# Inverse denominators spread on ScalarE and turned ahead of the values, with rank products, rotary multiply, bias and small products moved

## The edit

- In `attention` ScalarE copies the inverse denominators (128 x 4) into a tile `spread` (128 x 256), and TensorE turns that by two 128 x 128 transposes, ahead of the values of the same unit; the four matmuls of before are gone. `PV_done` now follows the values.
- VectorE's rotary (cosine) multiply of a step now stands ahead of the multiply by the inverses.
- The rank products are done two steps earlier, in the step of the gate product, in other columns of the bank, and the sends of rows start two steps earlier.
- In steps without a chunk of the next row the small products stand behind the values.
- `start` stores xn itself, with no bias; GpSimd adds the bias in `attention`, row by row.
- In `gates_and_first` the masked copies `gt_own` are made by ScalarE, in four pieces between the chunks, and TensorE's products of them stand three chunks later.

```diff
 start, gpsimd:
-            pool.wait_ge(m.weights_loaded, 16 * len(list(weight_loads(m, a))))
+            pool.wait_ge(s["zeroed"], 1)
             for b in range(TURNS):
-                pool.wait_ge(s["xn_ready"], NB * (b + 1))
-                if b >= 2:
-                    pool.wait_ge(s["biased_out"], 16 * b)
-                nc.gpsimd.tensor_tensor(m.xb[:, b % 2, :, :], m.xs[:, b % 2, :, :], bc(m.projb[:, None, :], [P, NB, D]), ALU.add).then_inc(s["biased"], 1)
...
+                pool.wait_ge(s["xn_ready"], NB * b + 1)
 start, sync:
+                sp.wait_ge(s["xn_ready"], NB * (b + 1))
+                sp.dma_start(a["xn"][:, b * NB * D:(b + 1) * NB * D], m.xs[:, b % 2, :, :].rearrange("p t d -> p (t d)")).then_inc(s[f"xn_out_{b % 2}"], 16)
                 sp.wait_ge(s["xT_ready"], b + 1)
 start, vector, centred:
-                    dve.wait_ge(s["biased"], b - 1)
+                    dve.wait_ge(s[f"xn_out_{b % 2}"], 16 * (b // 2))
 gates_and_first, vector (between first(3) and first(4)):
-                nc.vector.tensor_tensor(m.gt_own[:], bc(m.gt[:].rearrange("p (a h) -> p a h", h=4)[:, :, None, :], [P, NT * 4, NC, 4]),
-                                        bc(m.chunk[:, None, :, None], [P, NT * 4, NC, 4]), ALU.mult).then_inc(s["own_ready"], 1)
 gates_and_first, tensor:
-                for k in range(3, 6):
+                for k in range(3, 9):
                     products(k)
-                pe.wait_ge(s["own_ready"], 1)
+                pe.wait_ge(s["own_ready"], NC)
 gates_and_first, scalar:
+                def own(c):
+
+                    act.activation(m.gt_own[:, :, c, :], m.gt[:].rearrange("p (a h) -> p a h", h=NC), ACT.Copy, scale=m.chunk[:, c:c + 1]).then_inc(s["own_ready"], 1)
...
+                act.wait_ge(s["g_ready"], 1)
+                for c in range(NC):
+                    own(c)
+                    raw(3 + c)
+                for k in range(3 + NC, NP):
                     raw(k)
 attention, counts:
-        q, k = divmod(st - 14, 4)
+        q, k = divmod(st - 12, 4)
 attention, tensor, values:
-                        pe.wait_ge(s["rinv_ready"], u + 1)
+                        mm.then_inc(s["PV_done"], 1)
+
+                    def inverses(u):
+
+                        pe.wait_ge(s["spread_ready"], u + 1)
+                        if u >= 1:
+                            pe.wait_ge(s["yT_ready"], u)
                         for j in range(2):
-                            for half in range(2):
-                                n = 2 * half + j
-                                mm = pe.matmul(m.ps[DH * half:DH * half + DH, YP, (2 + j) * P:(3 + j) * P],
-                                               bc(m.rden[:, u % 2, n:n + 1], [P, DH]), m.ident[:], start=True, stop=True)
-                        mm.then_inc(s["PV_done"], 1)
+                            pe.transpose(m.ps[:, YP, (2 + j) * P:(3 + j) * P], m.spread[:, u % 2, j, :, :].rearrange("p h r -> p (h r)"), m.ident[:])
...
                         if prep_step(st) is not None:
                             prepare(prep_step(st))
-                        small_products(st)
+                            small_products(st)
                         if 1 <= st <= U:
+                            inverses(st - 1)
                             values(st - 1)
+                        if prep_step(st) is None:
+                            small_products(st)
 attention, vector:
+                        if counted is not None:
+                            count(counted)
+                        if prep_step(st) is not None:
+                            prepare_cos(nc, m, dve, s, prep_step(st), PREP_BANK, (1 + prep_step(st) // NP) % 2)
                         if 1 <= st <= U:
...
                             nc.vector.tensor_tensor(y, m.ps[:, YP, W:2 * W].rearrange("p (j i) -> p j i", j=2), y, ALU.mult).then_inc(s["yT_ready"], 1)
-                        if prep_step(st) is not None:
-                            prepare_cos(nc, m, dve, s, prep_step(st), PREP_BANK, (1 + prep_step(st) // NP) % 2)
 attention, scalar (new, called at step st for unit st, between the small copies and the exponentials):
+                    def spread(u):
+                        act.wait_ge(s["rinv_ready"], u + 1)
+                        if u >= 2:
+                            act.wait_ge(s["PV_done"], u - 1)
+                        nc.scalar.copy(m.spread[:, u % 2, :, :, :], bc(m.rden[:, u % 2, :].rearrange("p (h j) -> p j h", j=2)[:, :, :, None], [P, 2, 2, DH])).then_inc(s["spread_ready"], 1)
```

More of the change, by code:

```diff
@@ L457, in _ @@
                 nc.vector.tensor_scalar(m.gt[:], a1, 1.0 / 16.0, None, ALU.mult).then_inc(s["g_ready"], 1)
-                for k in range(4):
-                    first(k)
-                dve.wait_ge(s["g_ready"], 1)
-                nc.vector.tensor_tensor(m.gt_own[:], bc(m.gt[:].rearrange("p (a h) -> p a h", h=4)[:, :, None, :], [P, NT * 4, NC, 4]),
-                                        bc(m.chunk[:, None, :, None], [P, NT * 4, NC, 4]), ALU.mult).then_inc(s["own_ready"], 1)
-                for k in range(4, 7):
+                for k in range(5):
                     first(k)
@@ L467, in _ @@
                                         bc(m.tile_of_8[:, None, :, None], [P, TB, P // HR, NC]), ALU.mult).then_inc(s["tot_ready"], 1)
-                for k in range(7, NP + 1):
+                for k in range(5, NP + 1):
                     first(k)
@@ L493, in _ @@
                 mm.then_inc(s["in_done"], 1)
-                for k in range(6, 9):
-                    products(k)
+                products(9)
                 pe.wait_ge(s["tot_ready"], 1)
                 pe.matmul(m.ps[:, 3, 0:NT * NC], m.head_rows[:], m.tot_own[:].rearrange("p q t c -> p (q t c)"), start=True, stop=True).then_inc(s["tot_done"], 1)
-                for k in range(9, NP):
+                for k in range(10, NP):
                     products(k)
@@ L511, in _ @@
                 act.activation(a3, a2, ACT.Ln, bias=1.0).then_inc(s["l_ready"], 1)
-                for k in range(4):
-                    raw(k)
+                def own(c):
+                    act.activation(m.gt_own[:, :, c, :], m.gt[:].rearrange("p (a h) -> p a h", h=NC), ACT.Copy, scale=m.chunk[:, c:c + 1]).then_inc(s["own_ready"], 1)
+                raw(0)
+                raw(1)
+                raw(2)
                 act.wait_ge(s["rem_done"], 1)
                 act.activation(m.e_out[:], m.ps[:, 0, :], ACT.Exp).then_inc(s["exps"], 1)
-                for k in range(4, 7):
+                act.wait_ge(s["g_ready"], 1)
[3 more added lines that the diff above has]
+                for k in range(3 + NC, NP):
                     raw(k)
@@ L519, in _ @@
                 act.activation(m.e_in[:].rearrange("p b n -> p (b n)"), m.ps[:, 2, :], ACT.Exp).then_inc(s["exps"], 1)
-                for k in range(7, 10):
-                    raw(k)
                 act.wait_ge(s["tot_done"], 1)
                 act.activation(m.decay[:], m.ps[:, 3, 0:NT * NC], ACT.Exp).then_inc(s["exps"], 1)
-                for k in range(10, NP):
-                    raw(k)
                 act.wait_ge(s["exps"], 3)
@@ L646, in small_products @@
                             pe.wait_ge(s["chosen_ready"], counted + 1)
-                            pe.matmul(m.ps[:, PT_A, 0:E], m.before_bf[:], m.chosen[:, counted % 2, :], start=True, stop=True)
-                            pe.matmul(m.ps[:, PT_A, E:2 * E], m.ones_bf[:], m.chosen[:, counted % 2, :], start=True, stop=True).then_inc(s["rank_done"], 1)
+                            pe.matmul(m.ps[:, PT_A, E:2 * E], m.before_bf[:], m.chosen[:, counted % 2, :], start=True, stop=True)
+                            pe.matmul(m.ps[:, PT_A, 2 * E:3 * E], m.ones_bf[:], m.chosen[:, counted % 2, :], start=True, stop=True).then_inc(s["rank_done"], 1)
                         if k == 0:
@@ L672, in values @@
                             for half in range(2):
-                                pe.matmul(m.ps[DH * half:DH * half + DH, YP, 0:2 * P], m.v[:, r % 2, qt - 1 + kt, (2 * (g // 2) + half) * DH:(2 * (g // 2) + half + 1) * DH],
+                                mm = pe.matmul(m.ps[DH * half:DH * half + DH, YP, 0:2 * P], m.v[:, r % 2, qt - 1 + kt, (2 * (g // 2) + half) * DH:(2 * (g // 2) + half + 1) * DH],
                                           m.probT[:, u % 2, 2 * half:2 * half + 2, kt, :], start=(kt == first), stop=(kt == 1),
                                           skip_group_check=True)
-                        pe.wait_ge(s["rinv_ready"], u + 1)
-                        for j in range(2):
-                            for half in range(2):
-                                n = 2 * half + j
-                                mm = pe.matmul(m.ps[DH * half:DH * half + DH, YP, (2 + j) * P:(3 + j) * P],
-                                               bc(m.rden[:, u % 2, n:n + 1], [P, DH]), m.ident[:], start=True, stop=True)
-                        mm.then_inc(s["PV_done"], 1)
```

(36 more changed lines are left out.)

16 lines of the change are left out of this document (5 added, 11 removed).

## The program it belongs to

```python
xn = layernorm(x)
out = x + retention(xn) + ffn(xn)

# ffn: attention with 16 heads of 64, 4 key/value heads, a window of 128, a sink; then 4 of 32 experts
h = rmsnorm(xn, attn_norm_w)
q, k, v = split(h @ qkv_w + qkv_b); q, k = rope(q), rope(k)
logits = q @ k.T / 8, masked to i - 128 <= j <= i
attn = exp(logits - logaddexp(logsumexp(logits), sink))
x2 = xn + (attn @ v) @ proj_w + proj_b
h2 = rmsnorm(x2, ffn_norm_w)
topv, topi = top_k(h2 @ gate_w + gate_b, 4)
ffn = x2 + sum over the 4 of softmax(topv) * expert(h2)

# retention: 16 heads of 8, chunks of 32, decay gates
gt = log_sigmoid(xn @ Wgt) / 16        # its sums within a chunk and over chunks are taken in the stage gates_and_first
```

## The kernel as it stood

| | us |
| --- | --- |
| time, median of 3 (lowest, highest) | 1235.91 (1232.9, 1243.65) |
| the profiled execution's own time | 1238.44 |
| its span in the profile | 1236.4 |
| busy over the span: PE, PEld, DVE, ACT, POOL | 965.5, 715.5, 784.4, 609.8, 494.6 |
| 300 to 400 us (attention), busy: PE, PEld, DVE, ACT, POOL | 88.80, 64.04, 76.67, 73.33, 56.77 |
| the same at 600 to 680 us (no chunks of a next row) | 65.38, 50.81, 54.87, 53.64, 22.97 |
| granted TensorE clock: 120 to 680 us; 680 to 760 us; 760 to 1236 us | 1.00; 0.70; 0.78 |

### Profiler output for the unedited kernel

The page is one execution under the profiler, slowest core; times in us unless marked ns, Lnnn a source line. Parts: engine busy times, 40 slices in busy tenths (PEclk is TensorE's granted clock), DMA queues, the critical chain, the costliest instruction groups (busy, mean ns, idle before and its releaser), DMA issues. The chain is left out here.

```text
span 1236.4 us, 38713 instructions
## 1 busy us (share of the span) xinstructions
PE 965.5 (78%) x14451; PEld 715.5 (58%) x14466; DVE 784.4 (63%) x2693; ACT 609.8 (49%) x1963; POOL 494.6 (40%) x484
## 2 busy tenths in 40 slices
PE   3669899898898988889887159999887778666752
PEld 3436666666666666666666048888655455445542
DVE  5477778777787777778775327776554436434644
ACT  4547677777777777677675023333342213212300
POOL 2346267373764827557332400000077777300000
PEclk8689999999999999999999569999996767677765
DMA  8536011020211201112000364444211212100000
GB/s 227 178 102 179 10 65 66 34 74 27 74 56 44 74 25 65 55 49 72 21 19 17 88 214 134 130 137 134 84 53 52 58 54 56 39 8 8 11 12 19
DMA packets 97560, 87.30 MB, mean 71 GB/s; under 512 B 14944, under 2 KB 79072, under 8 KB 97376
## 3 DMA queue, kind: packets, MB, share of 16 engines
q1 hardware_dynamic: 82896, 59.66, 15.5%
q0 software_dynamic: 9296, 20.99, 5.6%
q10 hardware_dynamic: 5184, 4.19, 1.1%
HBM read 34.45 MB, written 29.36 MB: 52 GB/s over the span
## 5 line engine op out<-in xcount | busy, mean ns | idle before, releaser
L807 ACT ACTIVATE prob<-prob,negmx 128x257 f32<-128x257 f32 (+1 forms) x512 | 242.3, 477 | 33.3 <-DVE negmx L706 31.3
L706 DVE CUSTOM_DVE_ANT_0 prob<-ps,window,nsink 128x256 f32<-128x256 f32 (+1 forms) x512 | 196.4, 441 | 0.9 <-PE ps L606 0.9
L896 POOL DMA_INDIRECT slots_x<-h,slot x128 | 125.9, 983 | 176.3 <-DVE slot L753 151.7
L404 POOL TENSOR_TENSOR swapped<-swapped,rope_sin 128x512 f32<-128x512 f32 x80 | 104.4, 1307 | 120.1 <-DMA swapped<-raw 119.8
L1398 POOL DMA_INDIRECT weu<-slots_y,slot_y x64 | 64.3, 1004 | 207.4 <-issue 207.4
L606 PE MATMUL ps<-qk 64*128 64x256 f32 (+1 forms) x1024 | 132.9, 379 | 4.6 <-PEq L442 4.2
L673 PE MATMUL ps<-probT,v 128*64 128x256 f32 x896 | 124.9, 394 | 0.7 <-DVE yT L788 0.7
L788 DVE TENSOR_TENSOR yT<-ps,yT 128x256 f32<-128x256 f32 x128 | 54.4, 425 | 100.7 <-ACT yT L859 100.4
L374 PE MATMUL ps<-hTs,wqk 128*128 128x512 f32 x160 | 91.1, 658 | 30.8 <-DVE qk L412 23.2
L606 PEld LDWEIGHTS ps<-qk 64*128 64x128 f32 x1024 | 84.0, 189 | 31.6 <-issue 19.0
L1125 PE MATMUL ps<-vn,At 32*32 32x8 f32 x4096 | 51.0, 198 | 60.4 <-issue 59.3
(11 more groups left out here) (217 smaller groups left out, 1960.6 us busy)
## 6 DMA issues: line engine op xcount, KB each, us to landing
swapped<-raw SPq DMA_DIRECT2D x160, 128.0 KB, 2.0
xblk<-slots_x SPq DMA_DIRECT2D x160, 64.0 KB, 1.9
slots_y<-yblk SPq DMA_DIRECT2D x40, 256.0 KB, 2.2
weu<-in_W_up SPq DMA_DIRECT2D x8, 512.0 KB, 4.3
acc<-in_x SPq DMA_DIRECT2D x4, 512.0 KB, 7.7
xT_kept<-xT SPq DMA_DIRECT2D x4, 512.0 KB, 3.6
slots_x<-zero POOLq DMA_DIRECT2D x4, 512.0 KB, 6.4
x_biased<-xb SPq DMA_DIRECT2D x4, 512.0 KB, 3.6
```

The source lines that it names most:

```text
L404: nc.gpsimd.tensor_tensor(m.swapped[:, r % RING, :], m.swapped[:, r % RING, :], m.rope_sin[:], ALU.mult).then_inc(s["sin_ready"], 1)
L706: nc.vector.tensor_tensor_reduce(out=m.prob[:, u % 4, j, 1 + w0:1 + W], in0=S[u % 2][:, j, w0:W], in1=m.window[:, w0:W], scale=-(float(DH) ...
L807: nc.scalar.activation(m.prob[:, u % 4, j, w0:W + 1], m.prob[:, u % 4, j, 1 + w0:W + 2], ACT.Exp, bias=m.negmx[:, u % 2, j:j + 1], scale=-1.0,
L896: pool.indirect_dma_start(a["slots_x"][:, :], slots, m.h2[:, sent, :], None).then_inc(m.rows_sent, 16)
```

## On the chip

Change in run time: -5.4%.

The changed kernel takes 1170.72 us (median of 4 runs, 1166.47 to 1173.27) against 1236.16 us: the ratio is 0.946, with a 95% interval of 0.941 to 0.951. That is 65 us less, where 48 were forecast; the time lies in the range given.

A forecast was written before the change was run, and what follows sets the result against it. The prediction took TensorE, busy 88.8 of 100 us, to bound attention. Its terms summed as 1236 - 43 - 8 + 10 - 4 - 3 = 1188 us, with a range of 1160 to 1218 us.

The forecast's parts named there:

- TensorE binds, so the four matmuls taken off it are worth 43 us.: In attention: two transposes replacing four broadcast matmuls save TensorE, the binding engine, 0.34 us a unit, 43 us over 128 units.
- The cosine multiply gives back half of TensorE's wait, 8 us.: In attention: the earlier cosine multiply returns about half of TensorE's 0.2 us wait, some 8 us in 96 steps.
- ScalarE's copy costs 10 us in waits.: In attention: ScalarE's added 256-column copy, about 0.36 us a unit, makes waits that take back 10 us.
- the rival in the prediction: In attention: ScalarE's in-order chain sets the step, the copy adds 23 us, about 1252 us; chance of over 1% slower 0.05.
- 4 us in `start`, 3 in `gates_and_first`: First two stages: start ends about 4 us sooner without its last bias add; perhaps 3 us of TensorE's gt_own wait return.
- The term for the last add and its store: In start: without the last bias add, at 41.8 us behind a store, the stage ends about 4 us sooner.

## Review

### Why the time came out below the forecast, and for other reasons

**The main cause.** About 50 of the 65 us come from two moves of work in program order, in `attention`: VectorE's cosine multiply ahead of the multiply by the inverses, and the small products behind the values in steps without a chunk. The kernel before with these two moves alone took 1185.57 us against 1235.45. The cosine multiply alone gave 22 us (1212.38 against 1234.54) and the small products on top of it 27 (1185.57 against 1212.38). The rest was read from the traces and not run by itself: 8.3 us in `start`, 3.4 us in `gates_and_first` and 2.9 us at the end of `attention`, where rows are sent two steps earlier. 50 + 12 + 3 is 65. The last 3 are the weakest part: with the rank products and the sends put back in the changed kernel the end was 4.4 us longer, the stage up to there 3.9 us shorter, and the kernel's time (1174.52 us) not clearly another. That the first two stages gave their part, though rather 10 us than 12, is seen in more than one trace: in the four kernels with the old ones `attention` begins at 78.8 to 81.0 us, in all those with the new ones at 69.0 to 70.3 us.

**The step that failed: "TensorE binds, so the four matmuls taken off it are worth 43 us."** They are worth nothing that can be measured. With the broadcast matmuls put back in the changed kernel it took 1173.22 us, within the spread of the changed kernel's own four runs (1166 to 1173); with the transposes and ScalarE's copy for them put alone into the kernel before, it was 8 us slower (1242.22 against 1234.54 us). TensorE was busy 88.8 of 100 us of `attention` and still did not set the pace of most steps with a chunk. A circle did: chunk matmul, raw copy, two exponentials, yT copy, yT multiply, cosine multiply, next chunk, 4.31 us round in a step of the trace before. In 20 of 69 such steps ScalarE waited ahead of the yT copy, almost always for TensorE's values and matmuls of the inverses, so there the way led through TensorE; in the other 49 it came straight from its exponentials.

The trace before spoke against this step already. The prediction took the wait for the cosine multiply for most of TensorE's idle time, but from 200 to 600 us it is 16.5 of 45.1 us; the waits of the small products behind ScalarE's copy of the probabilities are 17.8 us there. It also counted 96 steps with a chunk, where there are 84.

The size was off too: two transposes cost 0.40 us a unit, not 0.27. That figure came from dividing 0.96 us for seven in a row. One by itself takes 0.28 us, so each of the other six added 0.11, and a pair would have come to some 0.39 us (an estimate from these two numbers).

The Trainium skill's Perfetto Trace Analysis, section "Identifying the Most-Contended Engine", says to optimize the engine with the highest occupancy first, but to judge TensorE's headroom by its FLOPs and its weight loads, as matmul busy time is a poor measure for it. The warning fits this case: TensorE's weight loads were busy 64.0 of 100 us, less than VectorE's 76.7, and work taken off TensorE gained nothing. Whether work taken off VectorE would have paid was not run; the two moves that paid took no work off any engine. Its section "Transposes" says to use transposes rather than standard matmuls for logical transposes, as they skip arithmetic. No gain of that kind is seen in one instruction here, 282 ns for a transpose and 273 ns for one of the matmuls; TensorE's 0.40 against 0.61 us a unit comes with two instructions in place of four.

**"The cosine multiply gives back half of TensorE's wait, 8 us."** The mechanism was right and the size was not: 22 us alone, and in the changed kernel its undoing costs 44 us (1214.4 us). In both kernels the gain is near the whole of the wait that TensorE shows with the old order, not half of it: 22 us of 23.2 alone, 44 of 47.4 in the changed kernel. The move is worth more there at least in part because ScalarE's copy into `spread` would lie in the circle as well: that copy, with its transposes and the old order, brought the 9 steps with a chunk from 43.4 to 44.4 us in the kernel before. They take 45.5 us in the changed kernel with the old order and 39.7 with the new one. What makes up the rest of the 44 us was not separated.

**"ScalarE's copy costs 10 us in waits."** In the new order it costs nothing that can be measured (1173 us without it, 1171 with it). In the old order it did (the 8 us above), and this was the mechanism of the rival in the prediction: that ScalarE's chain already sets the step, which would have given 1252 us. It held for most steps with a chunk of the kernel before; what it missed was that the same change takes ScalarE's exponentials and yT copy out of the circle.

**The small products' move was not priced at all.** It was in the diff, and it gave 27 us. The kernel before had the wait in its trace, 33 us of TensorE's idle time ahead of the small products, released by ScalarE's copy of the probabilities (waits in `attention`: us, times, longest):

```profile
PE ps L374 <- DVE qk L412: 23.2, 49, 0.8
PE ps L647 <- ACT probT L830: 11.7, 11, 1.3
...
PE ps L652 <- ACT probT L830: 7.3, 11, 0.7
PE ps L659 <- ACT probT L830: 7.3, 11, 0.7
PE ps L656 <- ACT probT L830: 6.7, 10, 0.7
```

With this move added to the cosine multiply's, 3.1 us of the 33 were left.

**"4 us in `start`, 3 in `gates_and_first`"** measured 8.3 and 3.4. Over all traces of kernels with the old and the new `start` it is 7 us between the means, so the 8.3 are partly chance. The term for the last add and its store had the right size: what follows TensorE's last products in `start` is 4.2 us shorter (2.3 in place of 6.5). The other 4.1 us had not been counted: these products end sooner. VectorE's operations that make xs are no longer held up beside GpSimd's adds, where two of them took 3.37 and 2.51 us in place of 0.34 and TensorE waited for them; how much of the 4.1 us is due to that was not run by itself.

So the forecast of 1188 us came near by luck: a gain that does not exist (43 us) stood in for two that do (22 and 27, where 8 had been counted).

**Open.** The small products' place is worth 27 us on top of the cosine multiply alone, but its undoing in the changed kernel costs only 15 (1185.47 us). TensorE's idle time ahead of small products is not smaller there with the old place (39 us), and 8 with the new one. But the new place brings another wait in the changed kernel, of the two transposes for the yT multiply, 1.0 us with the small products back and 16.5 with them moved:

```profile
PE ps L678 <- DVE yT L789: 16.5, 16, 1.5
```

31 us less of the one and 15.5 more of the other is near the 15 us; why this second wait is so much smaller in the kernel before with the two moves alone (4.0 us, ahead of its values) was not settled. What sets the pace of `attention` in the changed kernel was not found either: with the two moves alone TensorE is busy 522 of 543.5 us, in the changed kernel 503 of 545.6 us, and the stage is as long. The 2.2 us less in the last three stages, which the change does not touch, were not looked into.

### What to carry to other kernels

In a software-pipelined loop, follow one buffer round: who frees it, who refills it, and what each engine does in program order in between. Where the period of that circle is the period of the step, look first for an edit that shortens the circle: here that gave 22 us, and less work for the busiest engine, bought with one more copy in the circle, lost 8. Before reading a gain from an engine's busy share, look at each small operation that waits on a late result while ready work stands behind it in the same queue; moving it behind that work gave 27 us here. And the cost of a pair of instructions is not read by dividing the length of a long row of them, since the first one takes its full time.

### What the runs showed of the hardware

A VectorE operation of unchanged shape took its longer times more often. The comparison that makes `hot` from two tiles in SBUF had a median of 293 ns before (1364 at most) and 802 ns after. Its instructions in the changed kernel (min / median / max ns), and one of them with GpSimd's multiply beside it, from the timeline:

```profile
L729 DVE TENSOR_TENSOR hot<-idx,iota_e x32: 292/802/2101, 114.6 to 624.3; 128x128 f32<-128x128 uint32 x32
```

```profile
321.43 1.59 DVE L729 TENSOR_TENSOR hot<-idx,iota_e 128x128 f32<-128x128 uint32 x1
321.58 1.28 POOL L399 TENSOR_TENSOR swapped<-swapped,rope_sin 128x512 f32<-128x512 f32 x1
```

The comparison ends at 323.02 us, just behind GpSimd's multiply, which ends at 322.86. From 560 us on, where GpSimd has no rotary work, every one takes 0.29 or 0.30 us. The Trainium skill's SBUF — State Buffer, section "Who interferes with whom", says that a VectorE instruction with two SBUF inputs contends with a GpSimd instruction that reads SBUF; these rows agree. From 200 us on (to 600 before, to 540 after) the mean of one rose from 622 ns to 1098 ns. How often the two meet changes with small shifts in time: with the rank products put back in the changed kernel the median was 293 ns again, and the kernel took 1174.52 us against 1170.72. No run here shows that the slower comparison costs the kernel anything. In `start` of the kernel before two VectorE operations of 128 x 128, 0.34 us each elsewhere, took 3.37 and 2.51 us and ended just behind a GpSimd add, and there TensorE waited for them.
